# A feed-forward without its fold product: the halves are summed by the down projection, and the output bias moves to GpSimd

**Trace summary.** The page is one execution under the profiler, slowest core; times in us unless marked ns, Lnnn a source line. Parts: engine busy times, 40 slices in busy tenths (PEclk is TensorE's granted clock), DMA queues, the critical chain, the costliest instruction groups (busy, mean ns, idle before and its releaser), DMA issues.

```text
span 3728.6 us, 129467 instructions
## 1 busy us (share of the span) xinstructions
PE 3651.5 (98%) x44705; PEld 2370.6 (64%) x44705; DVE 2402.2 (64%) x7842; ACT 2435.1 (65%) x6846; POOL 1605.7 (43%) x4168
## 2 busy tenths in 40 slices
PE   8999999999999999999999999999999999999997
PEld 6666666666566666666666666666666666666664
DVE  4666666666666666666666666766756666666664
ACT  2666667667667666666666666676666676676664
POOL 3444443444444443444434444444434444444443
PEclk9999999999999999999999999999999999999998
DMA  4111111111111112111121111111121111111110
GB/s 164 59 47 56 53 54 61 53 47 61 60 47 61 53 47 68 53 47 61 47 60 58 45 56 53 55 60 53 47 69 53 47 61 53 54 61 53 47 61 27
DMA packets 123905, 212.31 MB, mean 57 GB/s; under 512 B 18177, under 2 KB 50945, under 8 KB 123218
## 3 DMA queue, kind: packets, MB, share of 16 engines
q1 hardware_dynamic: 123218, 203.52, 17.2%
HBM read 134.64 MB, written 34.77 MB: 45 GB/s over the span
## 4 chain that ended last, share of the span: by engine, by line
PE 89%; issue 4%; ACT 3%; POOL 1%; DVE 1%; ACTq 0%; DMA 0%; POOLq 0%; DVEq 0%; SPq 0%
PE d_bank L973 20%; PE pt_bank L1062 13%; PE d_bank L981 12%; PE d_bank L977 11%; PE s_bank L1005 9%; PE pv_bank L1091 9%; PE d_bank L984 3%; PE pv_bank L1094 3%; PE d_bank L991 3%; PE d_bank L966 2%; ACT probs L590 1%; PE pt_bank L1072 1%; PE d_bank L988 1%; ACT qt L578 1%; ACT tails L616 1%
## 5 line engine op out<-in xcount | busy, mean ns | idle before, releaser
L658 ACT ACTIVATE pts<-pt_bank 128x512 f32<-128x512 f32 (+1 forms) x1024 | 596.2, 582 | 1009.0 <-PE pt_bank L1062 1009.0
L973 PE MATMUL d_bank<-ht,wqkv 128*128 128x256 f32 x4160 | 1088.8, 385 | 1.3 <-issue 1.3
L521 POOL TENSOR_SCALAR_AFFINE_SELECT pts<-pts 128x256 f32<-128x256 f32 x896 | 380.2, 424 | 1581.6 <-ACT pts L658 1580.3
L590 ACT ACTIVATE probs<-probs,negm 128x272 f32<-128x272 f32 (+1 forms) x2052 | 1035.7, 506 | 33.8 <-DVE negm L803 33.8
L973 PEld LDWEIGHTS d_bank<-ht,wqkv 128*128 128x128 f32 x4160 | 720.9, 190 | 207.8 <-issue 151.3
L785 DVE COPY_PREDICATED s_bank<-beyond,s_bank 128x512 f32<-128x512 int8 x448 | 311.1, 694 | 590.6 <-PE s_bank L1005 589.5
L803 DVE CUSTOM_DVE_ANT_0 probs<-s_bank,mask_none 128x272 f32<-128x272 f32 x1664 | 635.3, 437 | 57.1
L1062 PEld LDWEIGHTS pt_bank<-ident,probs 128*128 128x128 f32 x3968 | 465.5, 141 | 321.4 <-issue 185.5
L1062 PE MATMUL pt_bank<-ident,probs 128*128 128x128 f32 x3968 | 624.0, 278 | 41.7 <-issue 22.8
L523 POOL TENSOR_SCALAR_AFFINE_SELECT pts<-pts 128x256 f32<-128x256 f32 x1024 | 473.9, 463 | 274.0 <-ACT pts L658 273.8
L981 PE MATMUL d_bank<-wo,ot 128*128 128x512 f32 x1040 | 531.1, 614 | 1.2 <-DVE tmp L827 1.2
(11 more groups left out here) (106 smaller groups left out, 3915.6 us busy)
## 6 DMA issues: line engine op xcount, KB each, us to landing
xin<-in_x SPq DMA_DIRECT2D x66, 512.0 KB, 4.9
x<-in_x SPq DMA_DIRECT2D x66, 512.0 KB, 3.7
out<-x SPq DMA_DIRECT2D x66, 512.0 KB, 2.8
xt<-in_x_t SPq DMA_DIRECT2D x64, 512.0 KB, 3.6
kw<-kw SPq DMA_DIRECT2D x64, 512.0 KB, 4.1
spread<-scr_s SPq DMA_DIRECT2D x64, 256.0 KB, 3.2
gab<-scr_g SPq DMA_DIRECT2D x8, 512.0 KB, 4.2
scr_s<-scale2t SPq DMA_DIRECT2D x256, 0.5 KB
```

What stands on the lines that cost most here:

```text
L521: pool.affine_select(out=pair[:, :, FAR, :], in_=pair[:, :, DIAG, :], compare_op=ALU.is_ge, fill=0.0, base=-1, pattern=[[0, 2], [-1, P]], ...
L590: act.activation(probs[:, h, lo:KEPT], probs[:, h, lo:KEPT], ACT.Exp, scale=-1.0, bias=negm[:, tile, h:h + 1], accum_out=sums[:, tile, h:h ...
L658: act.activation(pts[:, h:h + 2, lo:3, :], pt_bank[:, :].rearrange("p (a b n) -> p a b n", a=2, b=2)[:, :, lo - 1:2, :], ACT.Copy).then_in ...
L973: return pe.matmul(bk[:, gi * CH:(gi + 1) * CH], wqkv[:, k, col:col + P], ht[:, par, k, :], start=k == 0, stop=k == KD - 1)
```

**Starting point.**

| | before |
|---|---|
| time, median of 3 runs | 3728.15 us (3726.61 to 3729.08) |
| profiled execution | 3730.37 us, span 3728.6 us |
| TensorE busy | 3651.5 us, 98% |
| ScalarE, VectorE, GpSimd busy | 65%, 64%, 43% |
| granted TensorE clock, mean | 0.989 of full speed |
| chain that ended last | PE 89%, issue 4%, ACT 3% |

**Reference program.**

```python
# x: 8 x 2048 x 512; sa, ca, ga, sb, cb, gb: per batch, from c and wmod; |ga|, |gb| >= 0.25
h = _layernorm(x, axis=-1) * (1 + ca) + sa
x = x + ga * _L0_attn_ref(h, w_qkv, w_out)      # 16 heads of 32, window 256, prefix 16
h = _layernorm(x, axis=-1) * (1 + cb) + sb
# feed-forward, M = 64, INNER = 16:
s = jnp.einsum('btd,dm->btm', h, Win) + bin_
r = jax.nn.relu(s[..., None] * W1 + b1)         # 64 x 16 values for each token
g = jnp.einsum('btmh,mh->btm', r, W2) + b2
x = x + gb * (jnp.einsum('btm,md->btd', g, Wout) + bout)
```

**Modification.** The products `G` and the weights `fold` go. `acc` is the stationary operand of the down products itself, and the weights `wout2` hold `wout` twice, once for each half of the partitions, so that the product over 128 rows sums the halves. `b2` enters with the first accumulation, on the first 64 partitions (zero on the others). The output bias leaves the product: once per batch GpSimd multiplies it by the gate (`gate_bias`), and once per chunk it adds the result to both tiles of the residual (`bias`, slot 11). The weight 53 of `G` leaves the list, so the shares of the slots shift a little. At the start, `boutb` is loaded broadcast to 128 partitions, `gbb` is cleared, and two small copies are dropped.

```diff
-DENSE = [..., ("OP1", 2, 86), ("G", 1, 53),
-         ("OP1", 2, 86), ("V1", 2, 86), ("DN0", 1, 86), ...
+DENSE = [..., ("OP1", 4, 86), ("V1", 2, 86), ("DN0", 1, 86), ...
-BANKS = (("OP0", "QK1", "G", "V1", "DN1", "V2", "T2a", "T2b"), ("UP", "QK0", "OP1", "DN0", "QK2", "QK3"))
+BANKS = (("OP0", "QK1", "V1", "DN1", "V2", "T2a", "T2b"), ("UP", "QK0", "OP1", "DN0", "QK2", "QK3"))
...
-POOL_SLOTS = at_slots(*((8 * q + 6, f"K{q}") for q in range(QUADS)), *((END[x] + 1, x) for x in SUMS),
+POOL_SLOTS = at_slots((8, "GB"), (11, "BIAS"), *((8 * q + 6, f"K{q}") for q in range(QUADS)), *((END[x] + 1, x) for x in SUMS),
                       (10, "LN1"), (END["OP1"] + 3, "LN2"))
...
+            def gate_bias(s):
+                par = pool.snap((s.b + 1) % 2)
+                wait_apart(pool, (gates_loaded, s.b * 16 + (16 + CREDIT_G)))
+                pool.tensor_tensor(gbb[:, bass.ds(par, 1), :], gab[:, bass.ds(par, 1), 1, :],
+                                   boutb[:, :].unsqueeze(1), ALU.mult).then_inc(gbb_done, 1)
+
+            def bias(s):
+                par = pool.snap(s.f_col() % 2) if not isinstance(s.b, int) else NB % 2
+                wait_apart(pool, (gbb_done, s.b + (1 if s.first else 2)), (xn_ready, s.n(2, 4)),
+                           (add_done, s.n(4, CREDIT_ADD)), (res_loaded[s.k], s.base(16) + 16))
+                pool.tensor_tensor(x2[:, s.k, :, :], x2[:, s.k, :, :], gbb[:, bass.ds(par, 1), :].to_broadcast([P, 2, D]),
+                                   ALU.add).then_inc(biased, 1)
...
             def add(s, name, i):
                 down, t = name[0] == "D", int(name[2])
                 o = s.k if down else (s.k + 1) % 2
+                if down:
+                    pool.wait_ge(biased, s.n(1, 1))
...
                 if j == 0:
-                    ins = dve.tensor_scalar(acc[:, :], relu[:, 0, :], w2c[:, 0:1], None, ALU.mult)
+                    ins = dve.tensor_scalar(acc[:, :], relu[:, 0, :], w2c[:, 0:1], b2c, ALU.mult, ALU.add)
...
-                elif name == "G":
-                    bk = s.item(name)[0]
-                    dve.wait_ge(*s.ready(name))
-                    dve.tensor_scalar(gt[0:M, :], d_bank[bk][0:M, 0:CH], b2c, None, ALU.add).then_inc(dense_free[bk], 1)
...
-            def ffn_hidden(s, bk):
-                pe.wait_ge(acc_done, s.n(NJ, NJ))
-                return pe.matmul(bk[0:M, 0:CH], fold[:, :], acc[:, :], start=True, stop=True)
-
             def ffn_down(bk, t):
-                return pe.matmul(bk[:, :], gt[0:M + 1, t * P:(t + 1) * P], wout65[:, :], start=True, stop=True)
+                return pe.matmul(bk[:, :], acc[:, t * P:(t + 1) * P], wout2[:, :], start=True, stop=True)
...
                     elif name == "DN0":
-                        pe.wait_ge(*s.taken("G"))
+                        pe.wait_ge(acc_done, s.n(NJ, NJ))
```

More of the change, by code:

```diff
@@ L24 @@
 GROUPS, QUADS, PAIRS = SLOTS // 4, SLOTS // 8, SLOTS // 2
-DENSE = [("OP0", 2, 86), ("UP", 4, 43), ("OP0", 2, 86), ("QK0", 8, 43), ("QK1", 8, 43), ("OP1", 2, 86), ("G", 1, 53),
[1 row of a table removed]
+DENSE = [("OP0", 2, 86), ("UP", 4, 43), ("OP0", 2, 86), ("QK0", 8, 43), ("QK1", 8, 43), ("OP1", 4, 86), ("V1", 2, 86), ("DN0", 1, 86), ("V1", 2, 86), ("QK2", 2, 43), ("DN1", 1, 86), ("QK2", 6, 43),
          ("V2", 4, 86), ("QK3", 2, 43), ("T2a", 1, 44),
          ("QK3", 3, 43), ("T2b", 1, 44), ("QK3", 3, 43)]
-BANKS = (("OP0", "QK1", "G", "V1", "DN1", "V2", "T2a", "T2b"), ("UP", "QK0", "OP1", "DN0", "QK2", "QK3"))
+BANKS = (("OP0", "QK1", "V1", "DN1", "V2", "T2a", "T2b"), ("UP", "QK0", "OP1", "DN0", "QK2", "QK3"))
 ORDER = [name for items in BANKS for name in items]
@@ L86 @@
                      *((ACC_AT[j], f"A{j}") for j in range(8)),
-                     *((aside(END[x]), x) for x in ("OP0", "G", "DN0", "OP1", "DN1", "UP")),
+                     *((aside(END[x]), x) for x in ("OP0", "DN0", "OP1", "DN1", "UP")),
                      (9, "LN1"), (12, "Y"), *((z, f"Z{j}") for j, z in enumerate((18, 18, 24, 24))),
                      (aside(END["OP1"] + 2), "LN2"), (aside(END["OP1"] + 5), "X2"))
-POOL_SLOTS = at_slots(*((8 * q + 6, f"K{q}") for q in range(QUADS)), *((END[x] + 1, x) for x in SUMS),
+POOL_SLOTS = at_slots((8, "GB"), (11, "BIAS"), *((8 * q + 6, f"K{q}") for q in range(QUADS)), *((END[x] + 1, x) for x in SUMS),
                       (10, "LN1"), (END["OP1"] + 3, "LN2"))
@@ L131, in attention_block @@
         win2 = sb("win2", [P, KD, P])
-        fold = sb("fold", [P, M])
-        wout65 = sb("wout65", [M + 1, D])
+        wout2 = sb("wout2", [P, D])
+        boutb = sb("boutb", [P, D])
+        gbb = sb("gbb", [P, 2, D])
         small = sb("small", [P, 3 * NJ + 2])
         w1c, b1c, w2c = small[:, 0:NJ], small[:, NJ:2 * NJ], small[:, 2 * NJ:3 * NJ]
-        binc, b2c = small[:, 3 * NJ:3 * NJ + 1], small[0:M, 3 * NJ + 1:3 * NJ + 2]
+        binc, b2c = small[:, 3 * NJ:3 * NJ + 1], small[:, 3 * NJ + 1:3 * NJ + 2]
         modt = sb("modt", [P, 4, KD, NB + 2])
@@ L189, in attention_block @@
         acc = sb("acc", [P, CH])
-        gt = sb("gt", [M + 1, CH])
         cs = sb("cs", [P, 4, KD * NB])
@@ L220, in attention_block @@
         add_done, relu_ready, acc_done = sem("add_done"), sem("relu_ready"), sem("acc_done")
+        gbb_done, biased = sem("gbb_done"), sem("biased")
         stored = [sem(f"stored{i}") for i in range(2)]
@@ L314, in attention_block @@
         gate_rows = [tmp[0:NB, i, :] for i in range(2)]
-        SETUP_SILU, SETUP_MOD, SETUP_GATES, SETUP_DVE = 4, 6, 16, 22
+        SETUP_SILU, SETUP_MOD, SETUP_GATES, SETUP_DVE = 4, 6, 16, 20
         SETUP_PE = 6
-        W_LOADS = 14
+        W_LOADS = 15
         CONST = 20
         ZEROED = CONST + 2
-        EPI = ["UP", "OP0", "G", "OP1", "DN0", "DN1", "T2a", "T2b", "UP_", "G_", "DN0_", "DN1_"]
+        EPI = ["UP", "OP0", "OP1", "DN0", "DN1", "T2a", "T2b", "UP_", "DN0_", "DN1_"]
         def epi_item(name):
@@ L356, in _ @@
                 sp.dma_start(binc[rows, :], bin_.rearrange("(m a) -> m a", a=1)).then_inc(w_loaded, 16)
-            sp.dma_start(b2c, b2.rearrange("(m a) -> m a", a=1)).then_inc(w_loaded, 16)
-            sp.dma_start(wout65[0:M, :], wout).then_inc(w_loaded, 16)
-            sp.dma_start(wout65[M:M + 1, :], bout.rearrange("(a n) -> a n", a=1)).then_inc(w_loaded, 16)
+                sp.dma_start(wout2[rows, :], wout).then_inc(w_loaded, 16)
+            sp.dma_start(b2c[0:M, :], b2.rearrange("(m a) -> m a", a=1)).then_inc(w_loaded, 16)
+            sp.dma_start(boutb[:, :], bout.rearrange("(o n) -> o n", o=1).to_broadcast([P, D])).then_inc(w_loaded, 16)
             sp.wait_ge(setup_dve, SETUP_GATES)
@@ L473, in _ @@
             pool.memset(scale2[:, :], 0.0).then_inc(const_done, 1)
+            pool.memset(gbb[:, :, :], 0.0).then_inc(gbb_done, 1)
             assert n[0] + 6 == CONST, n[0]
@@ L544, in step @@
                                 deviations(s)
+                        elif name == "GB":
+                            if s.first and s.k == 0:
+                                gate_bias(s)
+                        elif name == "BIAS":
+                            bias(s)
                         elif name[0] == "K":
@@ L551, in _ @@
             last, beyond_last = (Step(pool, NC // 2, k, False, False, NB - 1, {}) for k in range(2))
+            bias(last)
             for i, name in enumerate(SUMS):
@@ L555, in _ @@
             norm((last, 2))
+            bias(beyond_last)
             for i, name in enumerate(("DN0", "DN1")):
@@ L727, in normalized @@
                                       ALU.subtract, ALU.mult).then_inc(xn_ready, 1)
-            chained(dve.memset(gt[M:M + 1, :], 1.0))
+            chained(dve.memset(b2c[M:P, :], 0.0))
             dve.wait_ge(setup_act, 1)
@@ L765, in _ @@
             stats_of(1, xin[:, 1, :, :])
-            for half in range(2):
-                rows = slice(half * M, (half + 1) * M)
-                chained(dve.tensor_copy(fold[rows, :], ident[rows, rows]))
             normalized(1, xn, xin[:, 1, :, :], (dense_ready[1], 1))
@@ L910, in epi_sum, with epi_hidden @@
                 gated(i, d_bank[bk], int(down), NB % 2, dense_free[bk])
-            def epi_hidden(s, own):
+            def epi_hidden(s):
                 for j in range(NJ):
                     accumulate(s, j)
-                dve.wait_ge(*epi_ready(own))
-                bk = epi_item(own)[0]
-                dve.tensor_scalar(gt[0:M, :], d_bank[bk][0:M, 0:CH], b2c, None, ALU.add).then_inc(dense_free[bk], 1)
             def epi_up(name):
@@ L925, in _ @@
             normalize(last, 0)
-            epi_hidden(last, "G")
+            epi_hidden(last)
             for name in SUMS:
@@ L932, in _ @@
             epi_up("UP_")
-            epi_hidden(beyond_last, "G_")
+            epi_hidden(beyond_last)
             for name in ("DN0", "DN1"):
@@ L1124, in dense @@
                     ins = ffn_up(bank_, atom)
-                elif name == "G":
-                    ins = ffn_hidden(s, bank_)
```

(4 more changed lines are left out.)

**Effect.** New time over old: 0.9905, so faster.

The changed kernel takes 3693.11 us (median of 4 runs, 3690.77 to 3693.36), the kernel before, on the same chip, 3727.79 us (3726.61 to 3729.08). The ratio is 0.9905, with a 95% interval of 0.9888 to 0.9923: 34.7 us faster, where 45 us were forecast. The profiled executions, whose rows stand here, took 3690.77 us (span 3689.0) and 3730.37 us (span 3728.6); their spans differ by 39.6 us.

What follows compares the result with a forecast made beforehand. The prediction took TensorE, busy for 98% of the span, to bound the kernel where the change acts. It summed 3728 - 43 (loop) - 3.5 (end) + 2 (setup) to about 3683 us, range 3674 to 3695.

Steps and rivals of the forecast that it cites:

- The fold's price, 0.67 us in each of 64 steps: TensorE in the loop: two out-projection products take 2.39 us with the fold, 1.72 us without; 43 us over 64 chunks.
- The down product on 128 rows for nothing: TensorE's down product takes 128 rows instead of 65; 65-row products already cost 0.87 us, so nothing is added.
- GpSimd catches up before anything needs it: GpSimd's queue: some 2.5 us added per chunk, mostly taken up by 1.93 us of idle time, caught up before the value products.
- The way to a slower kernel that the prediction named: A 5 us bias delays prefix packing past a weight load: some 0.8 us wait per chunk, about 3735 us; slower: 0.03.
- The end, 3.5 us: The two last chunks, in the open end: fold and copy of the folded sum gone, about 3.5 us saved.
- The setup, 2 us: Before the loop: a broadcast load and a memset are added, at most about 2 us.

**Why the prediction was right, and 10 us short.**

The main cause is TensorE's time. The fold product cost 0.67 us in each step of a loop whose every step TensorE bounds, and without it the loop is shorter by as much, wherever nothing else makes TensorE wait. With the products in their old slots and without the new bias, the loop took 3563.83 us where it took 3606.99 before: 43.2 us, against 43 forecast (up to 1.7 of them come from the granted clock, which was at the lower of its two levels for 30.7 us of the loop instead of 34.1). A product of the same size put back alone, its result unread, brought the middle steps from 55.73 back to the 56.39 us of before.

**The fold's price, 0.67 us in each of 64 steps: right in the steps where TensorE does not wait.** It was read as the difference of two stretches of the timeline (2.39 and 1.72 us for two products with and without a fold behind them), not as the duration of a record, and after the change the same stretch took 1.72 us.

**The down product on 128 rows for nothing: right.** Its records took 606 ns on average with 65 rows and 601 ns with 128. The Trainium skill says the same of small products ("TensorE: Matmul & The Clock Gate", section "Why this matters for your kernels": "K=32 single mm = same time as K=128"). This case's trace agrees with it for 65 rows.

**GpSimd catches up before anything needs it: right in the middle steps, wrong in the first step of each batch.** This is the step that failed. It was read from one step in the middle of a batch, where the bias of 2.36 us disappears in idle time: a middle step takes 55.90 us with and without it. In the first step there are fewer keys, the step is 3 us shorter, and the gate product of the batch stands in GpSimd's queue as well. There the packing of the prefix came 0.67 us late for TensorE, two shorter waits followed, and the step took 52.90 us with the bias and 51.42 us without. Over the loop the bias costs 3573.25 - 3563.36 = 9.9 us by the two traces, about the distance between the 43 us forecast for the loop and the 33.7 us that the trace shows. That the two agree so well is in part luck: the changed kernel's trace was at the lower level of TensorE's granted clock for a shorter time than the other two (23.9 us of its loop, against 34.1 us before and 34.1 us without the bias). At an equal clock the bias would cost up to 15 us, and the change would gain as little as 29 us in the loop (estimates: each is moved by half of the difference of 10.2 us, the lower level being half of full speed). The times of the runs point the same way: 3693.11 us with the bias and 3676.39 without. The way to a slower kernel that the prediction named was this wait, put down to a bias of 5 us in all 64 steps; it needs only 2.4 us, but comes in 8 steps.

**A cost that the prediction did not have: VectorE is held while GpSimd adds.** The copy of the reciprocals from SBUF to SBUF took 336 ns on average before, 763 ns after, and 346 ns again without the bias. The groups of VectorE before and after show it:

```profile
L817 DVE COPY rrep<-rinv 128x256 f32<-128x256 f32 x256 | 86.0, 336 | 8.8
```

```profile
L840 DVE COPY rrep<-rinv 128x256 f32<-128x256 f32 x256 | 195.3, 763 | 8.8
```

That is 109 us more of VectorE. It cost time only in the first steps, where TensorE waited some 0.27 us for these reciprocals, 2.2 us in all eight. The Trainium skill has the rule ("SBUF — State Buffer", section "Who interferes with whom"): VectorE and GpSimd share a pair of ports, and a copy within SBUF, or an instruction with two inputs in SBUF, can be shut out for the whole of a GpSimd instruction. The trace agrees: in each of the 64 steps of the loop such a copy began while the bias ran, and it ended 0.15 us behind the bias every time.

**The new spread over the slots, not priced at all: no effect in sum.** Slots 16 and 24 lost one product each, so the transposes of the slots behind them come sooner. That costs 0.17 us in a middle step (55.90 against 55.73 us with the old slots); that they wait there for ScalarE to empty their bank is an argument from the order of the slots and not shown. First and seventh steps give it back: without the bias, the loop took 3563.36 us in the new slots and 3563.83 us in the old ones.

**The end, 3.5 us: mis-sized; the traces show 8.3 us.** The prediction counted the fold and the copy behind it twice. But in the last chunks half of the out-projection stood behind the fold in TensorE's queue: it started only at 3690.14 us, after waits of 2.42 and 1.17 us, and the granted clock was then 0.63 of full speed on average (3690.0 to 3695.8 us), so for the greater part at the lower of its two levels. Its 8 records took 5.77 us, where the 8 ahead of the fold took 3.60, so the lower clock accounts for some 2.2 us of the gain. After the change, all 16 took 7.03 us at a clock of 1.00. From the start of the out-projection to the next transposes it was 3705.39 - 3681.88 = 23.5 us before and 3667.09 - 3650.56 = 16.5 us after, a gain of 7.0 us; from there to the end of the span the gain is 1.3 us. The size holds: behind its loop the kernel before took 51.8 us, and the six kernels without the fold there 43.1 to 43.6 us.

**The setup, 2 us: not shown.** The loop began 2.4 us later than before, but in the five runs made later, which all keep the added load, the loop began between 68.67 and 72.17 us, with 69.81 us before the change. The load has no cost that stands out from that spread.

**The 10 us, put together.** By the traces the loop fell 9.3 us short of its 43, the setup 0.4 us, and the end brought 4.8 us more than forecast: 39.6 us in all, 4.9 less than the 44.5 of the sum. The other 4.9 us are the spread of the runs: the medians differ by 34.7 us only, as the profiled execution of the changed kernel was its fastest, and that of the kernel before took longer than any of its four runs. The 5 us that the clock may have given the loop between these two executions are of the same size.

**What to carry to other kernels.**

Where one engine is busy without a gap, an instruction's price is the distance between its neighbours' starts with and without it, and taking it out returns that. What is moved to an engine with idle time has to be checked in the tightest step, not in a typical one: a batch's first step, where there is less work to hide it and more to do, here took back almost a quarter of the loop's gain (9.9 of 43 us) or more. A difference of some us between two traces should also be held against the time that each spent at the lower clock, before it is put down to an edit. And at the end of a program, look at what stands in a queue behind the instruction that is removed.

**What the runs showed of the hardware.**

- While GpSimd ran a float32 addition of 128x1024 (2.36 us), a VectorE copy within SBUF of 128x256 took 1.97 to 2.17 us instead of 0.29, 64 times out of 64 in the changed kernel, and ended 0.15 us behind the addition. With the bias in slot 2, a predicated copy whose data and mask both lie in SBUF took 1.70 us in the first steps, where it takes 0.73 on average in the changed kernel, and ended 0.56 us behind the addition. The same predicated copy with its data in PSUM, begun 56 times while the addition ran, kept its 0.70 us.
- A product put into time in which TensorE waits cost nothing here: the unread fold cost 0.66 us in a middle step, and in the first step of the first batch, where the granted clock stayed at its upper level with and without it, the step took 54.35 us with it and 54.45 without.
- At the turns of the loop TensorE waits for 2.5 to 3.7 us, and during most of these waits, or up to 1.5 us behind them, the granted clock fell to the lower of its two levels for 3.4 or 6.8 us. Over the loop that made between 10.2 us (the unread fold) and 37.5 us (the same kernel without it, where the clock fell in three first steps as well).
